# u's 128 columns instead of 120 of z's beside the router's second product, in a low-rank layer and FFN on one core

## The diff under test

u's 128 columns now stand first in M, right behind the router's, and all of them go along with the router's second product: the matmul grows from 256 to 264 columns. This is the product of u for the low part of x with the high part of M, token-major; ScalarE copies it out (u_share), VectorE transposes it in blocks, and it takes gated's trip through DRAM, whose buffers and transfers double in size. ScalarE brings it in order (share_in_order), and VectorE adds it to u's bank in a new instruction (u_sum) whose result is then split. In return u_of_x leaves out 4 of its 12 matmuls for each half, and z's matmuls are all 512 columns wide. The two instructions that copied the bias beside the shares of z, and the two that added it, are gone; the bias row is read directly. z has four banks instead of three. The order changes too: z of x of tile 3 goes ahead of gated, z of x of tile 4 stands between u of the first half and m of tile 0, m of tiles 0, 1 and 2 stand together, and u of the second half comes before m of tile 3.

```diff
-    RIDE = 120
+    U_COLS, Z_AT = slice(0, ER), ER
...
-    Z_BANKS = (0, 1, 2)
+    Z_BANKS = (0, 1, 2, 3)
...
-    LAST_Z_BANKS = (Z_BANKS[LAST % 3], 3)
+    LAST_Z_BANKS = (Z_BANKS[3], Z_BANKS[0])
...
-        blocks = sb("blocks", [P, 2, Q, HT, BLK], F32)
-        blocks_dram = nc.dram_tensor("blocks_dram", (2, P, Q, HT, BLK), F32, kind="Internal").ap()
-        gt_f = sb("gt_f", [P, 2, Q, HT, BLK], F32)
+
+        GATED, SHARE = 0, 1
+        blocks = sb("blocks", [P, 2, Q, 2, HT, BLK], F32)
+        blocks_dram = nc.dram_tensor("blocks_dram", (2, P, Q, 2, HT, BLK), F32, kind="Internal").ap()
+        gt_f = sb("gt_f", [P, 2, Q, 2, HT, BLK], F32)
+        u_share_t = sb("u_share_t", [P, HALF], F32)
+        u_f = sb("u_f", [P, HALF], F32)
...
-                sp.wait_ge(blocks_done, half + 1)
+                sp.wait_ge(blocks_done, 2 * (half + 1))
                 sp.dma_start(blocks_dram[half], blocks[:, half]).then_inc(blocks_out, 16)
                 sp.wait_ge(blocks_out, 16 * (half + 1))
                 for q in range(Q):
 
-                    rows = blocks_dram[half, :, q].rearrange("(i r) t c -> r i (t c)", r=BLK)
-                    sp.dma_start(gt_f[q * BLK:(q + 1) * BLK, half].rearrange("r i t c -> r i (t c)"),
+                    rows = blocks_dram[half, :, q].rearrange("(i r) s t c -> r i (s t c)", r=BLK)
+                    sp.dma_start(gt_f[q * BLK:(q + 1) * BLK, half].rearrange("r i s t c -> r i (s t c)"),
                                  rows).then_inc(gt_landed, 16)
...
-            def z_ride_out(half):
+            def share_out(half):
                 act.wait_ge(lo_done, split_no("inA 3"))
                 act.wait_ge(hl_summed, half + 1)
-                act.activation(z_bias[:, half * HT:(half + 1) * HT, 0:RIDE],
-                               ps[:, HL_BANK[half]:HL_BANK[half] + HT, 2 * HL:2 * HL + RIDE],
-                               ACT.Copy).then_inc(z_ride_done, 1)
-
-            def bias_rows(half):
-                act.wait_ge(bias_in, 16)
-                act.activation(z_bias[:, half * HT:(half + 1) * HT, RIDE:O],
-                               bias_b[:, RIDE:O].unsqueeze(1).broadcast_to([P, HT, O - RIDE]),
-                               ACT.Copy).then_inc(rows_done, 1)
+                act.activation(u_share[:, half * HT:(half + 1) * HT, :],
+                               ps[:, HL_BANK[half]:HL_BANK[half] + HT, 2 * HL:2 * HL + ER],
+                               ACT.Copy).then_inc(u_share_out, 1)
 
             def exp_margin(half):
                 act.wait_ge(margin_done, half + 1)
@@ -312,19 +309,23 @@
 
             def gated_high(half):
                 act.wait_ge(gt_landed, 16 * Q * (half + 1))
-                act.activation(by_block(gt[:, half, HI, :]), gt_f[:, half], ACT.Copy).then_inc(gt_hi_done, 1)
+                act.activation(by_block(gt[:, half, HI, :]), gt_f[:, half, :, GATED], ACT.Copy).then_inc(gt_hi_done, 1)
+
+            def share_in_order(half):
+                act.wait_ge(gt_landed, 16 * Q * (half + 1))
+                if half == 1:
+                    act.wait_ge(u_summed, 1)
+                act.activation(by_block(u_share_t[:]), gt_f[:, half, :, SHARE], ACT.Copy).then_inc(u_share_t_done, 1)
 
             def u_high(half):
-                act.wait_ge(u_done, half + 1)
-                act.activation(u[:, half, HI, :], ps[:, U_BANK, :], ACT.Copy).then_inc(u_hi_done, 1)
+                act.wait_ge(u_summed, half + 1)
+                act.activation(u[:, half, HI, :], u_f[:], ACT.Copy).then_inc(u_hi_done, 1)
 
             def bias_last(half):
 
-                act.wait_ge(zb_done, LAST - 2)
-                act.wait_ge(hl_summed, 1)
-                act.wait_ge(z_bias_done, 2)
-                act.wait_ge(rows_done, 2)
-                act.activation(ps[:, LAST_Z_BANKS[half], 0:O // 2], z_bias[:, LAST, LAST_COLS[half]],
+                act.wait_ge(zb_done, HT + half)
+                act.wait_ge(bias_in, 16)
+                act.activation(ps[:, LAST_Z_BANKS[half], 0:O // 2], bias_b[:, LAST_COLS[half]],
                                ACT.Copy).then_inc(last_seeded, 1)
...
-            z_ride_out(0)
+            share_out(0)
             exp_margin(0)
             hl_high_low(1)
-            z_ride_out(1)
+            share_out(1)
             exp_margin(1)
-            bias_rows(0)
             gated_high(0)
-            bias_rows(1)
+            share_in_order(0)
             square_z(0)
-            u_high(0)
             square_z(1)
             square_z(2)
+            u_high(0)
+            square_z(3)
             gated_high(1)
+            share_in_order(1)
             square_m(0)
-            square_z(3)
             square_m(1)
             square_m(2)
             square_z(4)
...
-                dve.transpose(blocks[:, half], gated[:].rearrange("p t (q c) -> p q t c", c=BLK)).then_inc(blocks_done, 1)
+                dve.transpose(blocks[:, half, :, GATED],
+                              gated[:].rearrange("p t (q c) -> p q t c", c=BLK)).then_inc(blocks_done, 1)
+
+            def share_blocks(half):
+                dve.wait_ge(u_share_out, half + 1)
+                dve.transpose(blocks[:, half, :, SHARE],
+                              u_share[:, half * HT:(half + 1) * HT, :].rearrange("p t (q c) -> p q t c", c=BLK)
+                              ).then_inc(blocks_done, 1)
 
             def gated_low(half):
                 dve.wait_ge(gt_hi_done, half + 1)
-                dve.tensor_tensor(by_block(gt[:, half, LO, :]), gt_f[:, half], by_block(gt[:, half, HI, :]).bitcast(F32),
-                                  ALU.subtract).then_inc(gt_lo_done, 1)
+                dve.tensor_tensor(by_block(gt[:, half, LO, :]), gt_f[:, half, :, GATED],
+                                  by_block(gt[:, half, HI, :]).bitcast(F32), ALU.subtract).then_inc(gt_lo_done, 1)
+
+            def u_sum(half):
+                dve.wait_ge(u_done, half + 1)
+                dve.wait_ge(u_share_t_done, half + 1)
+                dve.tensor_tensor(u_f[:], ps[:, U_BANK, :], u_share_t[:], ALU.add).then_inc(u_summed, 1)
 
             def u_low(half):
                 dve.wait_ge(u_hi_done, half + 1)
-                dve.tensor_tensor(u[:, half, LO, :], ps[:, U_BANK, :], u[:, half, HI, :].bitcast(F32),
+                dve.tensor_tensor(u[:, half, LO, :], u_f[:], u[:, half, HI, :].bitcast(F32),
                                   ALU.subtract).then_inc(u_lo_done, 1)
-
-            def add_ride_bias(half):
-                tiles = slice(half * HT, (half + 1) * HT)
-                dve.wait_ge(bias_in, 16)
-                dve.wait_ge(z_ride_done, half + 1)
-                dve.tensor_tensor(z_bias[:, tiles, 0:RIDE], z_bias[:, tiles, 0:RIDE],
-                                  bias_b[:, 0:RIDE].unsqueeze(1).broadcast_to([P, HT, RIDE]),
-                                  ALU.add).then_inc(z_bias_done, 1)
 
             def add_bias(t):
                 dve.wait_ge(z_done, t + 1)
-                if t % HT == 0:
-                    dve.wait_ge(z_bias_done, 1 + t // HT)
-                    dve.wait_ge(rows_done, 1 + t // HT)
+                if t == 0:
+                    dve.wait_ge(bias_in, 16)
                 if t >= 3:
                     dve.wait_ge(z_squared, t - 2)
                     dve.wait_ge(xz_done, t - 2)
-                dve.tensor_tensor(z_b[:, t % 3, :], ps[:, Z_BANKS[t % 3], :], z_bias[:, t, :],
+                dve.tensor_tensor(z_b[:, t % 3, :], ps[:, Z_BANKS[t % HT], :], bias_b,
                                   ALU.add).then_inc(zb_done, 1)
...
             gated_blocks(0)
+            share_blocks(0)
             hl_sum(1)
             gate_half(1)
             gated_blocks(1)
-            add_ride_bias(0)
+            share_blocks(1)
             gated_low(0)
-            add_ride_bias(1)
-            add_bias(0)
-            add_bias(1)
-            add_bias(2)
+            for t in range(HT):
+                add_bias(t)
+            u_sum(0)
             u_low(0)
             gated_low(1)
             finish(0)
-            add_bias(3)
             finish(1)
             finish(2)
             add_bias(4)
+            u_sum(1)
             u_low(1)
             finish(3)
...
-                        mm = pe.matmul(ps[:, bank, HL:2 * HL + RIDE], x_part(half, LO, k, cols),
-                                       MR[:, k, HL:2 * HL + RIDE],
+                        mm = pe.matmul(ps[:, bank, HL:2 * HL + ER], x_part(half, LO, k, cols),
+                                       MR[:, k, HL:2 * HL + ER],
                                        start=False, stop=(k == KC - 1), skip_group_check=True)
                 mm.then_inc(hl_done, 1)
 
             def z_product(t, k, i, j):
                 half = t // HT
                 lhs = x_part(half, i, k, tile_cols(t)) if k < KC else gt[:, half, i, tile_cols(t)]
-                cols = slice(RIDE, O) if k < KC and (i, j) == (LO, HI) else slice(0, O)
```

(50 more changed lines are left out.)

## What the kernel has to compute

```python
# x: (1024 tokens, 512); first layer, with a router over 8 experts of rank 16, language bias on the logits
base   = x @ W.T
logits = x @ Wr.T + one_hot(lang) * 5.0
gates  = scatter(softmax(top2(logits)))
h      = x @ A.T                                   # 8 experts * 16 = 128 columns
y      = base + 2.0 * (h * gates) @ B              # "gated" = h * gates * 2.0
# second layer
z = y @ V.T + b                                    # 512 columns
u = y @ C                                          # 128 columns
m = (u * p) @ G
gamma = minimum(0.5 * norm(z) / (norm(m) + 1e-6), 1.0)
out = x + z + gamma * m
```

## Baseline

| | |
|---|---|
| measured, 3 runs | 75.01 us median (74.95 to 75.95) |
| the profiled execution | 75.82 us, span of its records 74.0 us |
| TensorE (PE) busy | 68.9 us, 93% of the span; granted clock 1.0 |
| VectorE (DVE) busy | 46.0 us, 62% |
| ScalarE (ACT) busy | 39.3 us, 53% |
| GpSimd (POOL) busy | 9.3 us, 13% |
| chain that ended last | PE 93%, DVE 2%, ACT 1% |
| gated, first half: blocks written to DRAM / last landed | issued 32.72 us / its consumer starts 38.36 us |
| first matmul of gated | 41.07 us |

### Its profile

How to read it: one execution, slowest core, us unless ns; L and a number is a source line. 1 busy time by engine, 2 the same in 40 slices (tenths; PEclk the granted TensorE clock), 3 DMA queues, 4 the chain that set the end, 5 groups by cost and what they waited for, 6 DMA issues and landing times.

```text
span 74.0 us, 1112 instructions
## 1 busy us (share of the span) xinstructions
PE 68.9 (93%) x381; PEld 60.7 (82%) x381; DVE 46.0 (62%) x126; ACT 39.3 (53%) x88; POOL 9.3 (13%) x12
## 2 busy tenths in 40 slices
PE   5999999999999999999999999999999999999600
PEld 2389999999999999988888888888888888899500
DVE  0075609996499959899866373318195670818870
ACT  6365239975699534308328069571914619079500
POOL 1000000000000000000000089100603315060000
PEclk9999999999999999999999999999999999999999
DMA  0989999999995000003332500000306003030434
GB/s 8 297 251 312 340 397 326 414 416 403 385 387 194 3 0 0 4 9 142 85 112 87 127 15 0 0 0 0 146 6 260 18 31 120 0 142 0 154 129 142
DMA packets 5957, 10.85 MB, mean 147 GB/s; under 512 B 576, under 2 KB 2368, under 8 KB 5952
## 3 DMA queue, kind: packets, MB, share of 16 engines
q1 hardware_dynamic: 5952, 10.78, 41.3%
HBM read 8.16 MB, written 2.62 MB: 146 GB/s over the span
## 4 chain that ended last, share of the span: by engine, by line
PE 93%; DVE 2%; ACT 1%; DVEq 1%; issue 0%
PE ps L670 31%; PE ps L608 14%; PE ps L616 11%; PE ps L706 9%; PE ps L733 7%; PE ps L659 5%; PE ps L661 5%; PE ps L738 5%; PE ps L699 5%; DVE x_out L536 1%; ACT x_f L341 1%; DVE x_out L522 1%; DVEq L84 1%; DVE gamma L532 0%; DVEq L520 0%
## 5 line engine op out<-in xcount | busy, mean ns | idle before, releaser
L670 PE MATMUL ps<-MR,x 128*128 128x512 f32 (+1 forms) x84 | 18.8, 376 | 0.0
L670 PEld LDWEIGHTS ps<-MR,x 128*128 128x128 f32 x84 | 15.5, 188 | 2.6
L273 POOL TENSOR_TENSOR x_out<-x_out,z_b 128x512 f32<-128x512 f32 x7 | 9.0, 1294 | 56.5 <-DVE z_b L514 56.5
L425 DVE TENSOR_TENSOR fold<-fold_f,fold 128x384 fp32r<-128x384 f32 (+1 forms) x12 | 6.8, 601 | 7.6 <-ACT fold L279 7.4
L608 PE MATMUL ps<-fold 128*128 128x384 f32 x60 | 10.9, 334 | 0.0
L348 ACT ACTIVATE x_f<-z_b 128x512 f32<-128x512 f32 x7 | 4.4, 631 | 11.2 <-DVE z_b L514 11.1
L608 PEld LDWEIGHTS ps<-fold 128*128 128x128 f32 x60 | 10.3, 188 | 0.0
L616 PE MATMUL ps<-fold 128*128 128x256 f32 x60 | 9.2, 311 | 0.0
L616 PEld LDWEIGHTS ps<-fold 128*128 128x128 f32 x60 | 8.7, 214 | 0.5 <-ACT fold L279 0.3
L279 ACT ACTIVATE fold<-fold_f 128x384 fp32r<-128x384 f32 (+1 forms) x12 | 6.2, 553 | 5.4 <-DMA fold_f<-w_fold 5.4
L659 PE MATMUL ps<-MR,x 128*128 128x272 f32 x32 | 7.9, 288 | 0.0
(11 more groups left out here) (65 smaller groups left out, 81.2 us busy)
## 6 DMA issues: line engine op xcount, KB each, us to landing
x_f<-x SPq DMA_DIRECT2D x4, 512.0 KB, 9.5
x_out<-x_tok SPq DMA_DIRECT2D x2, 1024.0 KB, 13.4
out<-x_out SPq DMA_DIRECT2D x7, 256.0 KB, 2.0
fold_f<-w_fold SPq DMA_DIRECT2D x2, 640.0 KB, 7.5
fold_f<-w_fold SPq DMA_DIRECT2D x4, 192.0 KB, 3.4
fold_f<-w_fold SPq DMA_DIRECT2D x2, 256.0 KB, 3.5
blocks_dram<-blocks SPq DMA_DIRECT2D x2, 256.0 KB, 2.1
gt_f<-blocks_dram SPq DMA_DIRECT2D x8, 64.0 KB, 2.1
```

The lines of the kernel that those rows point to most:

```text
L273: pool.tensor_tensor(x_out[:, t, :], x_out[:, t, :], z_b[:, t % 3, :], ALU.add).then_inc(xz_done, 1)
L425: dve.tensor_tensor(lo, raw, hi.bitcast(F32), ALU.subtract).then_inc(lo_done, 1)
L670: return pe.matmul(ps[:, Z_BANKS[t % 3], cols], lhs, M_part(k, j, cols), start=(k == 0 and (i, j) == PRODUCTS[0]), stop=(k == KC and (i, j ...
```

## Expected

The prediction took TensorE to bound the kernel, its matmuls following without a gap until the last tile. It added 0.9 us of VectorE's and ScalarE's 1.3 us delay to 75.0 us, giving 75.9 us, range 74.8 to 76.7.

## Measured

New time over old: 1.0155, so slower.

| | before | after |
|---|---|---|
| median of 6 runs | 75.12 us (74.95 to 75.95) | 76.64 us (75.96 to 76.86) |
| ratio | | 1.0155, 95% interval 1.0103 to 1.0207 |
| the profiled execution, its span | 75.82 us, 74.0 us | 76.79 us, 75.0 us |
| TensorE busy | 68.9 us (93%) | 68.9 us (92%) |
| VectorE / ScalarE busy | 46.0 us (62%) / 39.3 us (53%) | 48.3 us (64%) / 37.7 us (50%) |

What follows compares the result with a forecast made beforehand.

Steps and rivals of the forecast that it cites:

- TensorE's own account: All matmuls on TensorE: eight of u go, 28 of z and 32 of the router grow; about -0.2 us, alone giving 74.8 us.
- The trip of gated through DRAM: Gated's way through DRAM: hidden by 2.8 us of z of x of tile 3, more than the extra transpose and doubled transfers.
- The late finishes: Finishes of tiles 0 to 2: begin near 53.1 us, run back to back at 1.30 us each, to 57.0.
- u's low part of the second half: VectorE's step behind the finishes, bias of tile 4 and u_sum: ends near 59.8 us instead of 58.48.
- a stall of TensorE of 0.4 us: Ahead of m of tile 4: TensorE stalls about 0.4 us, and its path ends 0.2 us later than before.
- What of VectorE's delay reaches the end: From the late finishes to the last sum of z: VectorE and ScalarE run 1.3 us late, 0.9 us taken at the end.
- The starting value: The 75.0 us to which the forecast adds 0.9 us.
- The new sum of u (u_sum) holding m of tile 0: Ahead of m of tile 0: u_sum holds it by 0.3 us, as the bias of tile 3 waits for GpSimd.
- the worst case: Whole kernel: all 1.3 us goes through and u_sum holds m of tile 0; 76.7 us, slower by over 2% given 0.21.

## Afterwards

### Why the prediction of 75.9 us, a little slower, came out, and where its sum was short

The change made the kernel slower by 1.55% (1.03% to 2.07%; medians 76.64 us against 75.12). The main cause in the changed kernel is that VectorE and ScalarE run late, not that TensorE has more to do: the new order puts the finishes of tiles 0, 1 and 2 (gamma and the blend, on VectorE) late and back to back, and what ScalarE and VectorE owe behind them (bias of tile 4, u's parts of the second half, finish of tile 3) stays about 1 us late until the end. With the new order alone, and the matmuls of the kernel before, the kernel was already 1.03% slower (0.35% to 1.7%), with TensorE in time. With all of the change kept, and only the 1.28 us load of the square root's table moved from ahead of the first finish into idle time, the loss was gone (ratio 1.0007, 0.9959 to 1.0055). The same move in the kernel before gave 0.998, so like for like the change then costs 0.3%, which the intervals do not tell from nothing.

This does not make the old order the better one. With u's columns beside the router's product and the old order kept, the kernel was slower by 1.85% (1.11% to 2.59%), and there TensorE did wait: 0.72 us for gated's longer trip and 0.42 us for u's low part. The new order removes these two waits and brings the late finishes in their place.

The forecast was 75.0 + 0.9 = 75.9 us. The measured 76.64 us lies inside the stated 74.8 to 76.7, but only 0.06 us below its upper end, and the interval of the ratio reaches just past the 2% under which it was forecast to stay. The direction and the mechanism came out; the sum was 0.74 us short (0.12 us in the starting value, 0.26 us in what the change adds by the ratio, 0.36 us between ratio and medians). Step by step:

- **TensorE's own account, forecast about even (-0.2 us).** Right. Eight matmuls of u went, 28 of z grew from 392 to 512 columns, 32 of the router grew by 8. TensorE's busy time is 68.9 us in both profiles, and its last group of matmuls starts 38.64 us behind the first of z against 38.51. That is 0.13 us more, which contains the stall of 0.42 us told below; without that stall (in the run with a shorter blend of tile 0) it is 38.23, so 0.28 us less than before.
- **The trip of gated through DRAM, forecast to be hidden by z of x of tile 3.** Right. The low part of gated ends at 41.78 us, and TensorE wants it at 43.69. With the old order kept it was not hidden: a stall of 0.72 us.
- **The late finishes, forecast from 53.1 to 57.0 us.** Right to 0.05 us: the first begins at 53.13 us and the bias of tile 4 follows at 57.02.
- **u's low part of the second half, forecast to end at 59.8 us, and a stall of TensorE of 0.4 us.** Right: it ends at 59.70. The first matmul of m of tile 4 comes at 59.76 instead of 59.47, and the group of three takes 0.98 instead of 0.85 us, together 0.42 us.
- **What of VectorE's delay reaches the end, forecast 0.9 of 1.3 us.** This is the term that was short in the time. The delay is 1.22 us at u's low part and at the finish of tile 3, 1.09 us at the bias of tile 5, 1.08 at that of tile 6, and 0.98 us at the last sum of z (0.89 us when both traces are counted from the first matmul of z). So it lost little, and at two places: before the change the bias of tile 5 waited 0.13 us for TensorE, and the last sum 0.1 us for ScalarE's square (reciprocal done at 70.10, sum at 70.24 us). The prediction read the last sum as having no idle time ahead of it, which missed this 0.1 us, and gave no row for the 0.4 us that it took to be absorbed; that its 0.9 is so near to 0.89 is in part luck. The measured times show 0.0155 x 75.12 = 1.16 us (0.77 to 1.55 by the interval). Of the 0.3 us between this and 0.89, about 0.1 us lies ahead of z of x, where the wider router's matmuls take longer; for the rest no row is named here, and the interval covers it.
- **The starting value, 75.0 us.** It was the median of three runs; six gave 75.12. The medians of before and after differ by 1.52 us where the ratio stands for 1.16, since two of the six runs of before took 75.9 us and do not show in its median.
- **The new sum of u (u_sum) holding m of tile 0, in the worst case only.** It did not: u's low part ended at 49.78 us and the matmuls of m began at 49.94 without a wait. It was close, as u's low part took 0.93 instead of 0.69 us.

That TensorE did not set the end is shown from both sides. With half of the matmuls of z of x of tile 6 left out (1.4 us), the last sum of z moved by 0.00 us and the ratio was 1.014. With 0.47 us less of VectorE's work at the first finish (tile 0's blend over 64 columns only), 17 us ahead of the end, the sum came 0.42 us earlier and the ratio fell to 1.0085 (1.0051 to 1.0118). The reason is the two-way hold between VectorE and ScalarE: behind the finish of tile 3 each bias, square, square of m, root and finish waits for the one before, and the lists are in fixed order. VectorE does stand idle there, by 2.27 us ahead of the finish of tile 4, but what it waits for is ScalarE's root, which hangs on VectorE's own late bias; so this idle time pays nothing back. In the kernel before this chain ran nearly as tightly, with 0.13 and 0.1 us to spare at the two places named above, and the change asked for 1.2 us.

In the new order, u's columns beside the router's product add a smaller part. The changed kernel's last sum is 0.23 us later than with the order alone (40.52 against 40.29 us from the first matmul of z); the ratios, 1.0155 and 1.0103, agree with this, but their intervals overlap, so this size stands on the trace alone.

The Trainium skill, "Perfetto Trace Analysis", section "Identifying the Most-Contended Engine", says to find the engine with the highest occupancy, judging TensorE by its share of the peak rate and by the busy share of its weight loads instead of its matmuls, and to optimize it first. By busy share that is TensorE here (weight loads 79%, matmuls 92%, VectorE 64%), and the runs do not agree: 1.4 us less on TensorE gave nothing, 0.47 us less on VectorE gave 0.42 us.

### What to carry to other kernels

Before an order is changed to hide one latency, write down for every engine the list of what stands behind the moved work, and ask of each wait what it waits for. An engine that is busy for 64% and idle in between can still have nothing to spare, when it waits there for a second engine that waited for it; then its delay comes out nearly whole (here 0.98 of 1.22 us). A saving of matmuls is worth little when it is paid with columns elsewhere (here 4096 columns of u against 3840 of z and 256 of the router), and moving away a table load of 1.28 us gave nothing or 1.1 us depending on whether the first root stands in the tight stretch.

### What the runs showed of the hardware that was not expected

An elementwise instruction of VectorE with both inputs in SBUF took up to 2.5 times as long while GpSimd's sum x + z, which reads SBUF too, was running. The low part of gated (128x512, both inputs in SBUF) took 0.69 us where GpSimd was idle, and for the second half, beside GpSimd's sums, 1.50 us in the changed kernel:

```profile
45.43 5.50 POOL L276 TENSOR_TENSOR x_out<-x_out,z_b 128x512 f32<-128x512 f32 x4 [44.46 <-DVE z_b L518]
...
49.98 1.50 DVE L498 TENSOR_TENSOR fold<-gt_f,fold 128x512 fp32r<-128x512 f32 x1 [0.21 <-ACT fold L312]
```

GpSimd's four sums end at 50.93 us and this instruction 0.55 us later, as if it had done its work only then. With the new order alone, u's low part, which there reads PSUM and SBUF, took 0.69 us at 47.82 us while GpSimd was busy, and the low part of gated 1.71 us from 48.95 us on. The change moved u's low part from PSUM to an SBUF input (u_f), and so into this: 0.93 us after, 1.73 us in the old order. This agrees with the Trainium skill, "SBUF — State Buffer", section "SBUF: two separate sides": VectorE and GpSimd share a pair of ports as an exclusive lock for a whole instruction, and a VectorE instruction with two SBUF inputs takes part in it against a GpSimd instruction that reads SBUF. In the changed kernel it cost nothing at the end, since the finish of tile 0 waited for ScalarE until 53.13 us anyway. In the old order it did cost: there the 1.73 us made TensorE wait 0.42 us ahead of m of tile 0. No run here takes GpSimd's sums away, so the reason rests on the agreement of these durations with the page.

The switch to the root's table took the 1.28 us of the load and no more: the load starts at 51.60 and the root at 52.89 us. With the load moved away the root came only 0.95 us earlier (counted from the first matmul of z), as it then waited 0.40 us behind the square. The Trainium skill, "ScalarE: Activation LUTs", section "What ACT_TABLE_LOAD costs", gives the same 1.28 us for the load and 1.38 us more for a drain; the trace agrees with the first and shows no time of 1.38 us between square, load and root.
